# First attention of a five-phase graph kernel: half of graph 0's softmax weights transposed by way of DRAM and VectorE, not TensorE

## What was changed

For graph 0 of each pair in the first attention, groups 0 and 1 (six of twelve heads, 384 KB) are no longer transposed by TensorE nor copied by ScalarE. SyncE stores them from `prob` to a tensor in DRAM once their exponentials are there, waits for that store, and loads them back with four DMAs, block column by block row, into `score[0]`, so that each 32x32 square stands in its transposed place; VectorE's 32x32 transpose writes them into `prob`. Semaphore counts follow. In SyncE's program the stores of results move behind the loads of the residual and the adjacency; in VectorE's, the value addition of graph 0 moves ahead of the row statistics, and the new transpose stands behind the row means.

```diff
--- before.py
+++ after.py
@@ -55,6 +55,8 @@
 
 
     h = [nc.dram_tensor(f"between_{n}", (GRAPHS, N, D), FP32).ap() for n in range(4)]
+    prob_rows = nc.dram_tensor("prob_rows", (N, R // 2, C, N), FP32).ap()
+    prob_squares = prob_rows.rearrange("(n i) r c (b e) -> b i (r c) n e", i=SQ, e=SQ)
     PHASES = [
         dict(kind="attention", k=0, p=0, r=0, src=t["x"], res=t["x"], dst=h[0], masked=True,
              weights=[t["L0_gnn_Wq"], t["L0_gnn_Wk"], t["L0_gnn_Wv"]], vectors=[t["L0_gnn_bv"]]),
@@ -212,6 +214,7 @@
         last_scale_ready, last_prob_ready = sem("last_scale_ready"), sem("last_prob_ready")
         probT_in_psum, probT_ready = sem("probT_in_psum"), sem("probT_ready")
         probT_rest_ready = sem("probT_rest_ready")
+        prob_saved, prob_blocked, prob_turned = sem("prob_saved"), sem("prob_blocked"), sem("prob_turned")
         att_in_psum, att_ready, att_lo_ready = sem("att_in_psum"), sem("att_ready"), sem("att_lo_ready")
         mixed_in_psum = sem("mixed_in_psum")
         weighted_ready = sem("weighted_ready")
@@ -239,6 +242,16 @@
 
         B_LEFT, B_RIGHT, GAIN, SHIFT, B_SELF = range(5)
 
+        def probT_count(ph, I, g, r):
+
+            if ph["masked"]:
+                return (2 * R - 2) * I + R * g + r - 2 + 1
+            return R * (2 * I + g) + r + 1 - 2 * PAIRS
+
+        def probT_copies(ph, I, copies):
+
+            return 4 * I + copies - 2 if ph["masked"] else 6 * I + copies - 2 * PAIRS
+
         block = ctx.enter_context(nc.Block())
 
         def slot_count(n, s):
@@ -354,6 +367,15 @@
 
                 hold(sp, res_used, 2 * (j + PAIRS * ph["r"] - 1))
                 sp.dma_start(x_res[s][:, :, :], pair_view(ph["res"])[j]).then_inc(res_loaded[s], 16)
+
+            def turn_prob(i):
+
+                sp.wait_ge(exp_ready, 2 * R * i + R // 2)
+                sp.dma_start(prob_rows, prob[0][:, 0:R // 2, :, :]).then_inc(prob_saved, 16)
+                sp.wait_ge(prob_saved, 16 * (i + 1))
+                for b in range(128 // SQ):
+                    sp.dma_start(score[0][b * SQ:(b + 1) * SQ, 0:R // 2, :, :].rearrange("i r c (n e) -> i (r c) n e", e=SQ),
+                                 prob_squares[b]).then_inc(prob_blocked, 16)
 
             def store(ph, i, g):
                 sp.wait_ge(result_ready, 2 * (i + PAIRS * ph["p"]) + g + 1)
@@ -381,16 +403,22 @@
                             load_x(*rows_of(ph, i + 3), 1 - s)
                     elif nph:
                         load_x(nph, nj, s)
+                    turning = ph["kind"] == "attention" and ph["masked"]
+                    if turning:
+                        turn_prob(i)
                     if is_first(i):
                         if ph["p"] + 1 < len(PHASES):
                             load_weights(PHASES[ph["p"] + 1])
-                    else:
+                    elif not turning:
                         for g in range(2):
                             store(ph, i - 1, g)
                     if ph["r"] is not None and not is_last(i):
                         load_res(ph, i + 1, 1 - s)
                     if nph:
                         load_adj(nph, nj, s)
+                    if turning and not is_first(i):
+                        for g in range(2):
+                            store(ph, i - 1, g)
 
                 run_pairs(sp, step, tail=4)
                 if ph["p"] + 1 < len(PHASES) and PHASES[ph["p"] + 1]["kind"] == "attention":
@@ -470,10 +498,12 @@
 
                 def await_first_probT(I, r):
 
-                    if r < 2:
-                        pe.wait_ge(probT_ready, 6 * I + r + 1)
+                    if r >= 2:
+                        pe.wait_ge(probT_rest_ready, 2 * I + r - 1)
+                    elif ph["masked"]:
+                        pe.wait_ge(prob_turned, I + 1)
                     else:
-                        pe.wait_ge(probT_rest_ready, 2 * I + r - 1)
+                        pe.wait_ge(probT_ready, probT_copies(ph, I, r + 1))
 
                 def transpose_prob(I, g, groups):
                     n = 2 * I + g
@@ -486,7 +516,7 @@
                             pe.wait_ge(prob_ready, 3 * (I - PAIRS * k) + 2 * g + r // 2 + 1)
                         if g == 0:
                             pe.wait_ge(scores_ready, R * (n + 1) + r + 1)
-                        else:
+                        elif r >= 2 or not ph["masked"]:
                             await_first_probT(I, r)
                         for m in range(C):
                             last = nc.tensor.transpose(SCORE_BANKS[r][:, m * 128:(m + 1) * 128],
@@ -501,7 +531,7 @@
                         await_first_probT(I, 1)
                         await_first_probT(I, 3)
                     else:
-                        pe.wait_ge(probT_ready, 6 * (I + 1))
+                        pe.wait_ge(probT_ready, probT_copies(ph, I, 6))
                     pe.wait_ge(v_ready, n + 1)
                     hold(pe, res_used, R0 + g - 1)
                     for m in range(C):
@@ -573,7 +603,7 @@
                         await_weight(2)
                     if ph["masked"]:
                         if main:
-                            transpose_prob(I, 0, range(R))
+                            transpose_prob(I, 0, (2, 3))
                         if opening:
                             opening_v(J, o, 0)
                             opening_v(J, o, 1)
@@ -779,7 +809,7 @@
                 def copy_probT(I, g):
                     n = 2 * I + g
                     for r in range(2 if g == 0 else R):
-                        act.wait_ge(probT_in_psum, R * n + r + 1)
+                        act.wait_ge(probT_in_psum, probT_count(ph, I, g, r))
                         nc.scalar.activation(prob[g][:, r], SCORE_BANKS[r][:, 0:D].rearrange("p (m q) -> p m q", m=C),
                                              ACT.Copy).then_inc(probT_ready, 1)
 
@@ -843,7 +873,8 @@
                         rows_high(ph, 1, 1)
                     if main:
                         exps(I, 1, (2,))
-                        copy_probT(I, 0)
+                        if not ph["masked"]:
+                            copy_probT(I, 0)
                         exps(I, 1, (3,))
                         if not ph["masked"]:
                             split_weights(p + 1, split_here(p + 1, i))
@@ -1058,6 +1089,8 @@
                             dve.wait_ge(adj_loaded[s], slot_count(I - PAIRS * k + PAIRS * p, s))
                         dve.wait_ge(scores_in_psum, n + 1)
                         hold(dve, exp_ready, R * (n - 1))
+                        if ph["masked"] and g == 0:
+                            hold(dve, prob_turned, I)
                         nc.vector.memset(turn[:, :], 0.0)
                     added = s_add[s] if ph["masked"] else adj_in[s]
                     for m in range(C):
@@ -1103,9 +1136,15 @@
                     nc.vector.tensor_tensor(heads, heads, p_scale[g][:, H:].unsqueeze(2).to_broadcast([128, H, N]),
                                             ALU.mult).then_inc(last_prob_ready, 1)
 
+                def turn_prob(I):
+
+                    dve.wait_ge(prob_blocked, 64 * (I + 1))
+                    nc.vector.transpose(prob[0][:, 0:R // 2, :, :].rearrange("p r m q -> p (r m q)"),
+                                        score[0][:, 0:R // 2, :, :].rearrange("p r m q -> p (r m q)")).then_inc(prob_turned, 1)
+
                 def copy_probT_rest(I):
                     for r in (2, 3):
-                        dve.wait_ge(probT_in_psum, R * 2 * I + r + 1)
+                        dve.wait_ge(probT_in_psum, probT_count(ph, I, 0, r))
                         nc.vector.tensor_copy(prob[0][:, r], SCORE_BANKS[r][:, 0:D].rearrange("p (m q) -> p m q", m=C)
                                               ).then_inc(probT_rest_ready, 1)
 
@@ -1169,13 +1208,14 @@
                         if i + 3 <= PAIRS:
                             transpose_rows(*rows_of(ph, i + 3), o)
                         copy_probT_rest(I)
+                        if opening:
+                            opening_v(J, o, 0)
                         if closing:
                             for g in range(2):
                                 row_stats(ph, i - 1, g)
                             for g in range(2):
                                 row_mean(ph, i - 1, g)
-                        if opening:
-                            opening_v(J, o, 0)
+                        turn_prob(I)
                         rcp_of_all(I, 0)
                         if opening:
                             opening_mask(i + 1, J, o)
```

## The program it belongs to

```python
def _L0_gnn_ref(input_graph, adj, Wq, bq, Wk, bk, Wv, bv, beta):
    ...
    q = _split_heads(input_graph @ Wq + bq)          # 12 heads of 32
    k = _split_heads(input_graph @ Wk + bk)
    v = _split_heads(input_graph @ Wv + bv)
    scores = jnp.einsum('bhqd,bhkd->bhqk', q, k) / jnp.sqrt(jnp.asarray(HD, input_graph.dtype))
    adj_e = adj[:, None, :, :]
    scores = scores + beta * adj_e
    scores = jnp.where(adj_e > 0, scores, jnp.asarray(-9000000000000000.0, scores.dtype))
    probs = jax.nn.softmax(scores, axis=-1)
    out = jnp.einsum('bhqk,bhkd->bqhd', probs, v)    # then heads side by side
...
x = _layernorm(x + _L0_gnn_ref(x, adj, ...), axis=-1)
```

## Baseline

| what | value |
|---|---|
| median of 3 runs | 2476.91 us (2476.07 to 2478.56) |
| the profiled execution | 2476.47 us, span 2474.7 us |
| TensorE busy | 2435.3 us (98%) |
| VectorE busy | 2270.0 us (92%) |
| ScalarE busy | 1670.1 us (67%) |
| GpSimd busy | 826.3 us (33%) |
| DMA, queue 1 | 35.0% of 16 engines' span |

### Its profile

The page is one execution under the profiler, slowest core; times in us unless marked ns, Lnnn a source line. Parts: engine busy times, 40 slices in busy tenths (PEclk is TensorE's granted clock), DMA queues, the critical chain, the costliest instruction groups (busy, mean ns, idle before and its releaser), DMA issues. The chain is left out here.

```text
span 2474.7 us, 71970 instructions
## 1 busy us (share of the span) xinstructions
PE 2435.3 (98%) x20544; PEld 2301.0 (93%) x20544; DVE 2270.0 (92%) x8796; ACT 1670.1 (67%) x5713; POOL 826.3 (33%) x1515
## 2 busy tenths in 40 slices
PE   8999999989999999999999999999999989999998
PEld 7999999989999999999999999989999989999997
DVE  6999888879998888999999899999999989999998
ACT  6999888974444444555655588877887765555555
POOL 1221221211111111343333355555555543343334
PEclk9999999999999999999999999999999999999999
DMA  6333333334233232534434432223322224434432
GB/s 148 74 78 85 85 83 73 79 81 113 66 68 71 62 74 70 148 90 101 102 89 106 107 98 64 64 64 78 72 64 64 73 59 95 106 92 99 105 89 80
DMA packets 636300, 211.73 MB, mean 86 GB/s; under 512 B 513008, under 2 KB 636144, under 8 KB 636144
## 3 DMA queue, kind: packets, MB, share of 16 engines
q1 hardware_dynamic: 636144, 210.19, 35.0%
HBM read 147.20 MB, written 62.91 MB: 85 GB/s over the span
## 5 line engine op out<-in xcount | busy, mean ns | idle before, releaser
L775 ACT ACTIVATE prob<-score,neg_max 128x128 f32<-128x128 f32 x1536 | 596.2, 394 | 75.3 <-DVE neg_max L1065 74.9
L626 PE MATMUL bank<-w_hi,xT_hi 128*128 128x384 f32 x1728 | 598.6, 346 | 0.0
L626 PE MATMUL bank<-w_hi,xT_lo 128*128 128x384 f32 x1728 | 582.2, 337 | 0.0
L626 PE MATMUL bank<-w_lo,xT_hi 128*128 128x384 f32 x1728 | 582.0, 337 | 0.0
L626 PEld LDWEIGHTS bank<-w_lo,xT_hi 128*128 128x128 f32 x1728 | 325.7, 188 | 0.0
L626 PEld LDWEIGHTS bank<-w_hi,xT_hi 128*128 128x128 f32 x1728 | 325.2, 188 | 0.0
L626 PEld LDWEIGHTS bank<-w_hi,xT_lo 128*128 128x128 f32 x1728 | 324.8, 188 | 0.0
L775 ACT ACTIVATION_READ_ACCUMULATOR prob<-score,neg_max 128x1 f32 x1536 | 295.5, 192 | 0.0
L882 ACT ACTIVATE side_hi<-score 128x384 fp32r<-128x384 f32 x192 | 101.0, 526 | 210.8 <-DVE score L1353 210.8
L430 PE MATMUL bank<-xT_hi,w_hi 128*128 128x256 f32 x1152 | 212.7, 293 | 10.8 <-ACT w_hi L696 8.4
L492 PE MATMUL bank<-ident,prob 128*128 128x128 f32 x1536 | 200.4, 277 | 7.6 <-POOL prob L1491 3.9
(11 more groups left out here) (125 smaller groups left out, 6262.0 us busy)
## 6 DMA issues: line engine op xcount, KB each, us to landing
between<-y_out SPq DMA_DIRECT2D x256, 192.0 KB, 1.9
x_in<-between SPq DMA_DIRECT2D x512, 96.0 KB, 2.9
x_res<-between SPq DMA_DIRECT2D x96, 384.0 KB, 3.3
adj_in<-in_adj SPq DMA_DIRECT2D x160, 128.0 KB, 3.0
x_in<-in_x SPq DMA_DIRECT2D x128, 96.0 KB, 3.1
x_res<-in_x SPq DMA_DIRECT2D x32, 384.0 KB, 3.4
out_dram<-y_out SPq DMA_DIRECT2D x64, 192.0 KB, 1.9
w_raw<-in_L_gnn_Wk SPq DMA_DIRECT2D x2, 576.0 KB, 5.5
```

What stands on the lines that cost most here:

```text
L626: last = nc.tensor.matmul(dst, xT[a][:, c, g * N:(g + 1) * N], w[b][:, weight, c, :], start=x == 0, stop=x == len(steps) - 1)
L775: last = nc.scalar.activation(prob[g][:, r, m, :], score[g][:, r, m, :], ACT.Exp, bias=neg_max[g][:, hd:hd + 1], scale=-1.0, accum_out=p_s ...
```

## On the chip

Run time went up by 0.89%.

The changed kernel takes 2499.02 us (median of 4 runs, 2497.14 to 2501.22) against 2476.57 us before: ratio 1.0089, 95% interval 1.0076 to 1.0102. It is slower by 22 us. The prediction was 2458 us, faster.

What follows compares the result with a forecast made beforehand. TensorE was taken to set the pace in the first attention. Removed transposes gave 0.7 us a step, less 0.1 for the near tie: 0.6 us, 19 us in 32 steps, with the trip hidden; predicted 2458 us, range 2451 to 2473.

Steps and rivals of the forecast that it cites:

- The round trip through DRAM: First attention, each step: 384 KB stored and loaded back in 6.4 us, blocks there at about 312.7 us, hidden from VectorE.
- a load in squares: Price for loading the 384 KB back: 2.95 us, with the store priced like it as a bound.
- A slack of 1.4 us: Blocks at about 312.7 us, VectorE at its new transpose after 314.1; less the 0.7 us by which the step shrinks.
- VectorE's arrival: VectorE comes to the new transpose behind the value bias addition, which ended at 314.1 us; exponentials end near 306.3 us.
- Six transposes: TensorE, each first-attention step: six of 24 transposes removed, worth 0.70 us on the path, since twelve take 1.41 us.
- two engines that nearly tie: TensorE and VectorE cost each other a little per step: 0.1 us taken back, leaving 0.6 us a step, 19 us in all.
- the forecast's 16.6: Length of one first-attention step over two graphs before the change, 16.6 us; 32 steps make about 530 us.
- 15.7 and 15.9 us: Forecast step needs after the change: VectorE 15.7 us (16.6 - 1.85 + 0.97), TensorE 15.9 us (16.6 - 0.7).
- VectorE's transpose: Added to each first-attention step: one VectorE transpose of 128x768, priced at 0.97 us; VectorE has room, barely.
- The strongest way to the other side: Trip takes 8 to 9 us, VectorE loses 1 us beyond slack each step; near 2490 us; slower by over 0.2%: 0.08.

## Afterwards

### Why the prediction was wrong

The main cause, shown: VectorE stands still for the blocks. The weights leave for DRAM when their exponentials are done and come back 7.8 to 9.6 us later, and the window in which that is hidden is 7.9 us. With store and loads left out the kernel took 2471.9 us instead of 2499.0; with all transfers kept but nobody waiting for the loads to land it took 2475.5 us. So the wait for the loads, with all that follows from it, is worth 23.5 of the 27 us that the trip costs, and the traffic and SyncE's issues and waits 3.6. The rest of the miss is a gain that did not come: without the trip the kernel was 5 us faster than before and not 19. Together, 27 and 14 us, they are the 41 us between the predicted 2458 and the measured 2499.

Point by point:

- *The round trip through DRAM was priced at 6.4 us (store, loads and half a microsecond of hand-over) and was to hide; it takes 7.8 to 9.6.* This is the step that failed. The 2.95 us that the prediction took for a load in squares was the length of SyncE's row, the time to issue its four DMAs; the page of the kernel before has 3.1 us from issue to landing for each of them. In the changed kernel the last of them is issued 2 us behind the first and lands 3.2 us later, so the loads need 5.1 to 6.1 us and not 2.95 where VectorE waits for them. The store was priced too high (2.95 us, measured 2.3 to 2.8 in a quiet queue) but took 3.0 to 3.8 us in steps 3 to 12.
- *A slack of 1.4 us was forecast.* VectorE's arrival was forecast well: 314.1 - 306.3 = 7.8 us behind the exponentials, and 7.9 us in the kernel without the trip. With the right price there was no slack at all: VectorE waited 11.2 us for the blocks in nine early steps and 3.4 us in fifteen late ones. TensorE came to stand for 2.0 to 4.4 us in the start and in two later places, and behind these stands its granted clock was at 1.2 GHz for 17 us in all, where the kernel before and the one without the trip kept 2.4 GHz from 25 to 530 us. That part of the loss, at most 6.4 us by an estimate from those stretches, is not in the forecast either; it is not shown by a run of its own.
- *SyncE's order was left out of the sum.* It issues the x loads right ahead of the store, once the results of the pair before are out. In steps 2 to 9 VectorE spends another 1.3 us a step on the next phase's weights (0.61, 0.55 and 0.15 us) between its new transpose and the results; so the results, the x loads and then the store came late and close together, and the late blocks made the next results late. Moving the x loads a step earlier, and nothing else, brought the kernel to 2484.7 us, 14.4 us less; in its profiled execution, the fastest of ten at 2479.0 us, each of the ten early steps is 1.5 us shorter. That the order costs this is shown; that VectorE's 1.3 us are what keeps late steps out of it is read from the timelines and was not tried.
- *The start was left out as well.* In step 0 SyncE waits for the exponentials ahead of the next phase's weights (issued at 36.8 instead of 23.2 us) and ahead of the x loads of pair 4 (43.3 instead of 30.0 us; their issue takes over 9 us in both kernels, behind those weights). VectorE then waited 4.0 us for x in step 1. This is also where the 3.6 us of the trip that nobody waits for lie: from the second scores of step 0 to the first store of results it took 30.3 us there and 26.8 without the trip, while the steps behind it took the same time. With those x loads ahead of SyncE's wait, and the others a step earlier, VectorE's wait for x vanished, and its wait for the blocks grew in part in its place. The stretch from the second scores of step 0 to the first store of results fell from 33.8 to 30.7 us, against 26.6 before the change; with the move of the other x loads alone it was 32.1.
- *Six transposes would give TensorE 0.7 us a step, less 0.1 for two engines that nearly tie: 0.6 us, 19 in all.* This is the term that was too large. The transposes take 0.65 us, but a late step gains only 0.3: 16.4 us before (the forecast's 16.6 was the distance of one pair of x loads; from store to store it is 16.4), 16.1 without the trip. The transposes had covered VectorE's way from the scores to the bias of k; without them TensorE stands 0.41 us ahead of the values' projection. The kernel without the trip gained 5 us on the kernel before and not 19. Adding busy times per engine gave 15.7 and 15.9 us, and the step lasts 16.1. That VectorE's load as a whole does not set a late step is shown by leaving out its 0.95 us transpose too: 16.1 us again. That the chain from the scores by way of VectorE to the bias of k and back to TensorE sets it is read from the hole and not shown: moving 1.1 us of VectorE's work out of that stretch halved the hole and opened a wait for the late transpose instead, with late steps of 16.2 us (2476.3 us in all). Whether another order of VectorE's program gets the rest is open, and so is what the change's moves in the programs of SyncE and VectorE, which the kernel without the trip keeps, cost by themselves.
- *VectorE's transpose would take 0.97 us.* It takes 0.95 to 0.98 us. With it left out as well the kernel without the trip takes 2466.8 instead of 2471.9 us; 1.5 of the 5.1 us lie in the kernel before, which was faster beside it too, and about 2 in the steps around the 11th, where VectorE also prepares the next phase's vectors. The Trainium skill says in "VectorE: DVE Perf Modes", section "The three transpose paths", that VectorE transposes in 32x32 blocks only. The kernel agrees: one instruction of 0.98 us turns the 96 blocks of a 128x768 tile, each in its place, and the price hung on what brings them into place, the 7.8 to 9.6 us by way of DRAM.
- *The strongest way to the other side* was named: a trip of 8 to 9 us that holds VectorE in mid-step. It came about, with 2490 us forecast for it, where any outcome slower than before had a chance of 0.08. But the cost was not 1 us in every step. Profile against profile, the changed kernel and the one without the trip differ by 7.0 us in the start, by 16.1 us in the ten early steps and by 4.7 us in the twenty behind them. The start and SyncE's order were not in it, and they carried the time up to 2499.

### What to carry to other kernels

Price a chain of DMAs by issue plus landing: for several issues in a row, the gap between issues times their number less one, plus the landing time of the last; the row of the issuing engine tells only the first part. Then compare the chain with the window from the producer's end to the point where the consumer comes up, and look at what the issuing engine has to send just ahead of it. And when work leaves the engine that sets the pace, ask which wait of that engine it had been covering: here a wait of 0.41 us came up behind 0.65 us of work that was gone.

### What the runs showed of the hardware

- A store of 384 KB lands in 2.3 to 2.8 us on a quiet queue, in 3.0 to 3.8 us when four 96 KB loads in 128-byte pieces were issued just ahead of it, and in 6.0 us, once, behind three weight matrices and their vectors. The Trainium skill says in "DMA: Bandwidth & Descriptors", section "Latency and other measured facts", that a transfer's fixed cost is mostly the access to HBM and is smaller when HBM is lightly loaded. The trace agrees in direction; whether HBM or the queue's own order was the cause was not told apart.
- SyncE needs about 0.67 us per issue of such a load, and a group of four issues stretched to 9.2 us behind the weights (9.6 us in the kernel before). What held the issues was not told apart.
- The extra 384 KB each way per step, which raised the DMA share from 0.33 to 0.53, cost nothing that can be seen from the 1st to the 31st store as long as nobody waited for it: 482.4 us with and without. The 3.6 us in the whole kernel lie in the start, behind SyncE's wait.
- Behind stands of TensorE of 2.2 and 3.1 us the granted clock fell from 2.4 to 1.2 GHz; from 249 to 253 us its mean was 0.57 of full speed, with TensorE busy for 3.9 of the 4 us. Behind one of 2.7 us in the kernel without the trip it stayed at 1.00.
